# Three orderings in a two-FFN, one-attention block: input load queues, FFN bank waits, and the attention message behind the next block's score chain

### Which function is being tuned?

```python
# per batch item: x is [2048, 1024]
x = x + 0.5 * ffn(layernorm(x))
x = x + attn(layernorm(x))
x = x + 0.5 * ffn(layernorm(x))

def attn(x):                                   # W_q, W_k: [32, 1024]
    sim = x @ x.T / sqrt(1024)                 # strictly causal
    A = top-8 of each row of sim               # 0/1 adjacency
    score = where(A, (x @ W_q.T) @ (x @ W_k.T).T / sqrt(32), -1e9)
    msg = softmax(score) @ x
    blended = mix * x + (1 - mix) * msg
    return gelu(blended * gain + bias) * scale

def ffn(x):                                    # 8 experts, d_ff 2048, all computed
    w, idx = top-2 of softmax(x @ gate_w.T), renormalised
    x1 = silu(x @ w1[e].T); x3 = x @ w3[e].T
    return sum over the chosen e of w[e] * ((x1 * x3) @ w2[e].T)
```

### Which lines change?

Three things change.

1. Of the 8 input loads of 1 MB, the odd ones are issued from ScalarE's queue; before, all were issued from SyncE's.
2. In the FFN, the w1 matmuls of token tile j wait for bank j alone. Before, all waited for bank 3 and, at k = 0, for the last copy into `c_rep`.
3. In the attention, the loop body is cut into `emit_chain`, `emit_tp` (the transposes) and `emit_msg`. Message step S is emitted after the chain of block 4S+4 and ahead of that block's transposes. The steps inside each part are the same.

```diff
-                "sync", lambda s, c=c: s.dma_start(
+                "sync" if c % 2 == 0 else "scalar",
+                lambda s, c=c: s.dma_start(
                     out=self.x_fm[:, c * T:(c + 1) * T], in_=self.d_x[:, c]),
                 inc=f"Xx{c}"))
...
-                    g1 = self.bank_free[3]
-                    g1b = crep_ready if k == 0 else None
                     g3 = self.bank_free[7]
                     for j in range(NJ):
                         for c in range(NCH):
...
-                                waits=[xn_cj[c][j], tok_w1, g1, g1b],
+                                waits=[xn_cj[c][j], tok_w1, self.bank_free[j]],
...
+        for b in range(4 * ATTN_SB):
+            emit_chain(b)
+            if b % 4 == 0 and b > 0 and ATTN_MSG:
+                emit_msg(b // 4 - 1)
+            emit_tp(b)
+        if ATTN_MSG:
+            emit_msg(ATTN_SB - 1)
```

More of the change, by code:

```diff
@@ L701, in attention @@
         last_x = xn_tm_last
-        for S in range(ATTN_SB):
-            sc_top = 16 if S == 0 else 4 * (S + 1)
[L704 to L723, removed]
-                    ev = p.emit("scalar",
[L725 to L760, removed]
-                else:
[L762 to L810, removed]
-                             lambda v, W=W: v.reduce_max(
-                                 self.negmax, self.scorem[:, 0:W], axis=AX.X, negate=True),
-                             waits=sel_toks + [prev_exp], inc="VE")
-                texp = p.emit("scalar",
-                              lambda s, W=W: s.activation(
-                                  self.attnb[:, 0:W], self.scorem[:, 0:W], AF.Exp,
-                                  bias=self.negmax[:, 0:1], accum_out=self.rsum[:, 0:1]),
-                              waits=[trm, prev_rinv, prev_tp_last], inc="SC")
-                prev_exp = texp
-                tra = p.emit("scalar",
-                             lambda s: s.activation(self.rinv, self.rsum, AF.Ln),
-                             waits=[texp], inc="SC")
-                tri_ = p.emit("scalar",
-                              lambda s: s.activation(self.rinv, self.rinv, AF.Exp,
-                                                     scale=self.cvals[:, 3:4]),
-                              waits=[tra], inc="SC")
-                prev_rinv = tri_
-                tab = p.emit("vector",
-                             lambda v, W=W: v.tensor_scalar(
-                                 self.attnb[:, 0:W], self.attnb[:, 0:W],
-                                 self.rinv[:, 0:1], None, ALU.mult),
-                             waits=[tri_, prev_tp_last], inc="VE")
-                for sc in range(sc_top):
-                    sl = sc % 8
-                    if sc < npref:
-                        tt = self.tp(self.psT(sl),
-                                     self.attnb[:, sc * 128:(sc + 1) * 128],
-                                     self.identb,
-                                     waits=[tab, self.slot_free[sl % 2]], inc="PE")
-                        prev_tp_last = tt
-                        ev = p.emit("scalar",
-                                    lambda s, sc=sc, bb=bb, sl=sl: s.activation(
-                                        self.attnT[:, sc * TW + bb * 128:
-                                                   sc * TW + (bb + 1) * 128],
-                                        self.psT(sl), AF.Copy),
-                                    waits=[tt, self.attnT_free], inc="SC")
-                        self.slot_free[sl % 2] = ev
-                        attnT_sc = ev
-                    else:
-                        ev = p.emit("vector",
-                                    lambda v, sc=sc, bb=bb: v.memset(
-                                        self.attnT[:, sc * TW + bb * 128:
-                                                   sc * TW + (bb + 1) * 128], 0.0),
-                                    waits=[self.attnT_free], inc="VE")
-                        attnT_ve = ev
-            attnT_ready = attnT_sc
-            msg_last = None
-            if not ATTN_MSG:
-                last_x = attnT_ready
-                continue
@@ new lines, in attention, with emit_chain @@
+        st = {"prev_exp": prev_exp, "prev_rinv": prev_rinv,
+              "prev_tp_last": prev_tp_last, "prev_tth": prev_tth,
+              "prev_sel": prev_sel, "tab": {}, "attnT_sc": {}, "attnT_ve": {},
+              "last_x": last_x, "msg_last": None}
+        sim_free2 = [None, None]
+        def emit_chain(b):
+            simb = self.simb if b % 2 == 0 else self.simb2
+            jmax = b // 4
+            W = T if b == 0 else (jmax + 1) * TW
+            sim_ev = []
+            for j in range(jmax + 1):
+                bank = j % 2
+                tok = None
+                for c in range(NCH):
+                    tok = self.mm(ps[bank][:, :],
+                                  self.xn[:, c * T + b * 128: c * T + (b + 1) * 128],
+                                  self.xn[:, c * T + j * TW: c * T + (j + 1) * TW],
+                                  start=(c == 0), stop=(c == NCH - 1),
+                                  waits=[xn_cj[c][b // 4], xn_cj[c][j],
+                                         self.bank_free[bank]],
+                                  inc="PE" if c == NCH - 1 else None)
+                ev = p.emit("scalar",
+                            lambda s, j=j, bank=bank, simb=simb: s.activation(
+                                simb[:, j * TW:(j + 1) * TW], ps[bank][:, :],
+                                AF.Copy),
+                            waits=[tok, sim_free2[b % 2]], inc="SC")
+                self.bank_free[bank] = ev
+                sim_ev.append(ev)
+            td = p.emit("vector",
+                        lambda v, b=b, simb=simb: v.tensor_tensor(
+                            simb[:, b * 128:(b + 1) * 128],
+                            simb[:, b * 128:(b + 1) * 128], self.tri, ALU.add),
+                        waits=[sim_ev[-1], self.tok_consts, sim_free2[b % 2]],
+                        inc="VE")
+            tu = None
+            wmask = T if b == 0 else (jmax + 1) * TW
+            if (b + 1) * 128 < wmask:
+                tu = p.emit("vector",
+                            lambda v, b=b, wmask=wmask, simb=simb: v.memset(
+                                simb[:, (b + 1) * 128: wmask], NEGBIG),
+                            waits=[td], inc="VE")
+            wmax = (b + 1) * 128
+            t8 = p.emit("vector",
+                        lambda v, wmax=wmax, simb=simb: v.max(
+                            self.top8, simb[:, 0:wmax]),
+                        waits=[td, tu, st["prev_tth"]] + sim_ev, inc="VE")
+            p.emit("vector", lambda v: v.engine_nop())
+            tth = p.emit("vector",
+                         lambda v: v.tensor_scalar(self.thr, self.top8[:, 7:8],
+                                                   THRFLOOR, None, ALU.max),
+                         waits=[t8], inc="VE")
+            st["prev_tth"] = tth
+            if b == 0:
+                tmk = p.emit("vector",
+                             lambda v, W=W, simb=simb: v.tensor_single_scalar(
+                                 self.mask8[:, 0:W], simb[:, 0:W],
+                                 self.thr[:, 0:1], ALU.is_ge),
+                             waits=[tth, st["prev_sel"]], inc="VE")
+            else:
+                tmk0 = p.emit("vector",
+                              lambda v, W=W, simb=simb: v.tensor_single_scalar(
+                                  self.scorem[:, 0:W], simb[:, 0:W],
+                                  self.thr[:, 0:1], ALU.is_ge),
+                              waits=[tth, st["prev_sel"], st["prev_exp"]], inc="VE")
+                tmk = p.emit("vector",
+                             lambda v, W=W: v.tensor_scalar(
+                                 self.scorem[:, 0:W], self.scorem[:, 0:W],
+                                 -NEGMASK, NEGMASK, ALU.mult, ALU.add),
+                             waits=[tmk0], inc="VE")
+            sim_free2[b % 2] = tmk
+            jmaxb = b // 4
+            sel_toks = []
+            for j in range(jmaxb + 1):
+                bank = 4 + j % 2
+                tsc = self.mm(ps[bank][:, :],
+                              self.q_sb[:, b * 128:(b + 1) * 128],
+                              self.k_sb[:, j * TW:(j + 1) * TW],
+                              True, True,
+                              waits=[qk_ready, self.bank_free[bank]], inc="PE")
+                if b == 0:
+                    tse = p.emit("vector",
+                                 lambda v, j=j, bank=bank: v.select(
+                                     self.scorem[:, j * TW:(j + 1) * TW],
+                                     self.mask8[:, j * TW:(j + 1) * TW],
+                                     ps[bank][:, :],
+                                     self.negb[:, 0:1].broadcast_to((128, TW)),
+                                     add_drain=True),
```

(88 more changed lines are left out.)

### What does the profiler show before the change?

How to read it: one execution, slowest core, us unless ns; L and a number is a source line. 1 busy time by engine, 2 the same in 40 slices (tenths; PEclk the granted TensorE clock), 3 DMA queues, 4 the chain that set the end, 5 groups by cost and what they waited for, 6 DMA issues and landing times.

```text
span 6378.6 us, 69360 instructions; the slowest of 8 cores (6363.4 to 6378.6 us)
## 1 busy us (share of the span) xinstructions
PE 5843.8 (92%) x26222; PEld 2574.6 (40%) x26222; DVE 2274.3 (36%) x3841; ACT 851.9 (13%) x1540; POOL 346.0 (5%) x667
## 2 busy tenths in 40 slices
PE   3999999999999999995545499999999999999999
PEld 0444444444444444441212144444444444444444
DVE  4333333333333333333334433333333333333333
ACT  1111111111111111112222111111111111111111
POOL 0000000000000000000000000000000000000000
PEclk6999999999999999996667699999999999999999
DMA  2222222222222222220000022222222222222223
GB/s 60 34 36 39 38 40 40 40 33 38 39 38 39 37 38 37 39 38 0 0 1 0 0 36 35 39 37 40 40 40 35 35 39 37 39 38 39 37 39 84
DMA packets 95369, 222.73 MB, mean 35 GB/s; under 512 B 10820, under 2 KB 11076, under 8 KB 92996
## 3 DMA queue, kind: packets, MB, share of 16 engines
q0 software_dynamic: 92592, 201.52, 21.0%
q1 hardware_dynamic: 2452, 16.79, 0.7%
HBM read 411.34 MB, written 8.39 MB: 66 GB/s over the span
## 4 chain that ended last, share of the span: by engine, by line
PE 89%; DVE 5%; ACT 3%; issue 2%; DMA 0%; DVEq 0%; ACTq 0%; SPq 0%
PE ps L230 88%; DVE arena L398 1%; DVE xn L403 1%; PE ps L236 1%; ACT arena L332 1%; DVE arena L535 1%; DMA x_fm<-x 0%; DVE negmax L811 0%; ACT arena L815 0%; ACT arena L842 0%; DVE top L746 0%; ACT arena L686 0%; DVE arena L795 0%; DVE arena L763 0%; DVE arena L771 0%
## 5 line engine op out<-in xcount | busy, mean ns | idle before, releaser
L230 PE MATMUL ps<-xn,w1p 128*128 128x512 bf16 x8192 | 1840.1, 383 | 15.1 <-DVE arena L535 15.1
L230 PE MATMUL ps<-xn,w3p 128*128 128x512 bf16 x8192 | 1809.9, 379 | 0.0
L230 PE MATMUL ps<-arena,w2p 128*128 128x512 bf16 x8192 | 1773.3, 379 | 0.0
L590 DVE TENSOR_TENSOR arena<-ps,arena 128x512 bf16<-128x512 f32 x1024 | 708.4, 692 | 2348.9 <-PE ps L230 2348.7
L586 ACT ACTIVATE arena<-ps 128x512 bf16<-128x512 f32 x1024 | 611.6, 597 | 4643.2 <-PE ps L230 4643.1
L230 PEld LDWEIGHTS ps<-xn,w1p 128*128 128x128 bf16 x8192 | 808.3, 99 | 1006.4 <-issue 61.8
L230 PEld LDWEIGHTS ps<-arena,w2p 128*128 128x128 bf16 x8192 | 801.6, 98 | 966.5
L230 PEld LDWEIGHTS ps<-xn,w3p 128*128 128x128 bf16 x8192 | 801.3, 98 | 966.8
L635 DVE TENSOR_TENSOR x_fm<-x_fm,ps 128x512 f32<-128x512 f32 x1024 | 704.3, 688 | 1046.8 <-PE ps L230 1046.8
L596 DVE TENSOR_TENSOR arena<-arena 128x512 bf16<-128x512 bf16 x1024 | 435.8, 426 | 108.4 <-DVE arena L590 2.7
L550 POOL DMA_DIRECT2D w1p<-w x256 | 136.5, 533 | 3082.4 <-PE ps L230 3038.3
(11 more groups left out here) (109 smaller groups left out, 892.7 us busy)
## 6 DMA issues: line engine op xcount, KB each, us to landing
w1p<-w POOLq DMA_DIRECT2D x256, 256.0 KB, 4.0
w3p<-w POOLq DMA_DIRECT2D x256, 256.0 KB, 4.2
w2p<-w POOLq DMA_DIRECT2D x128, 512.0 KB, 8.0
x_fm<-x SPq DMA_DIRECT2D x8, 1024.0 KB, 20.8
y<-x_fm SPq DMA_DIRECT2D x8, 1024.0 KB, 5.0
wqt<-wq POOLq DMA_DIRECT2D x1, 64.0 KB, 3.3
wkt<-wk POOLq DMA_DIRECT2D x1, 64.0 KB, 9.1
gbt<-gb SPq DMA_DIRECT2D x1, 8.0 KB, 1.7
```

Of the source, the lines that this page charges most:

```text
L230: t.matmul(out, lhsT, rhs, start=start, stop=stop),
L590: lambda v, x3sl=x3sl, j=j: v.tensor_tensor(x3sl, ps[4 + j][:, :], self.c_rep[:, j * TW:(j + 1) * TW], ALU.mult),
```

### What were the times without the change?

| what | value |
|---|---|
| timed runs | 6682.62 and 7288.8 us, median 6985.71 us |
| profiled execution, its own time | 6380.82 us |
| its span on the slowest core | 6378.6 us (all cores 6363.4 to 6378.6) |
| TensorE matmul busy | 5843.8 us, 92% |
| VectorE busy | 2274.3 us, 36% |
| ScalarE busy | 851.9 us, 13% |
| chain that ended last | PE 89%, DVE 5%, ACT 3%, issue 2% |

### What did the forecast say?

TensorE was taken to bound the FFNs, most of the span; in the attention TensorE, VectorE and ScalarE take turns. Savings of 11 + 1 + 3 = 15 us gave 6682.62 - 15 = 6668 us, range 6340 to 7000 us.

### Did it help?

The kernel now needs 0.52% less time.

The changed kernel took 0.9948 of the time of the kernel before, 95% interval 0.993 to 0.9965. The profiled execution took 6343.35 us (its span 6341.8 us on the slowest core), against 6380.82 us (span 6378.6 us): about 37 us less. The medians over all executions, 6577.6 us (28 runs) against 6767.36 us (27 runs), can't be compared, since in many executions of either kernel the cores of one or both dies ran at a lower granted clock throughout; all comparisons here are of undisturbed executions or of the cores of an undisturbed die.

The account below looks back on a forecast made before the run.

Parts of the forecast that it names:

- 11 us from the FFN waits: Both FFNs, expert starts: only the third of three TensorE waits for c_rep copies goes, 11 us off for 16 experts.
- 1 us from the loads: Input loads at the start: 1 us off in the sum, from a second queue that can save 2 us at most.
- 3 us from the attention order: Attention, message steps 0 to 2 against the next block's chain: together about 3 us off.
- Faster and well within 2%: Whole kernel: 15 us off, 0.2%; chances 3% faster by over 2%, 95% within 2%, 2% slower by over 2%.
- 16 x 0.7 = 11 us: Both FFNs: the third wait of each expert, about 0.7 to 1.4 us, goes; 0.7 taken for 16 experts.
- 2 us at most: Input loads: TensorE's last wait for x was 1.46 us, so a second queue can save no more than 2 us.
- 5 us less, 3 us more and 1 us less: Attention, message steps 0, 1, 2: step 0 wins about 5 us, step 1 loses 3, step 2 wins about 1.
- two message chunks hide under the chain: Attention, message step 1: two chunks of matmuls hide under the chain; chunks are emptied after it, 8 x 3.01 = 24.1 us.
- predicted 6668 us: Whole kernel: the faster timed run less the gain, 6682.62 - 15 = 6668 us; range 6340 to 7000 us.

### Why was the prediction right or wrong?

The prediction said 15 us less (0.2%), as 11 us from the FFN waits, 1 us from the loads and 3 us from the attention order. The change brought about 37 us (ratio 0.9948, interval 0.993 to 0.9965). Faster and well within 2% was right; the size was too small by more than half.

- **Main cause.** The FFN bank waits carry the gain: with them alone changed, the kernel took 0.9944 of the time before (interval 0.992 to 0.9968), and with the other two parts alone 1.0004 (0.9984 to 1.0023). An expert start is the place where four small gate matmuls and their copies stand ahead of the first w1 matmuls. The 16 starts took 36.2 us less on the slowest core. 9.4 us of this are the wait itself (16 times 0.94 - 0.35 = 0.59 us). The other 27 us are falls of TensorE's clock to 1.2 GHz in the first w1 matmuls after a start: before, at 11 of the 14 starts that aren't the first of an FFN, after at none.
- **The step that failed: the term "16 x 0.7 = 11 us" for the FFN.** The prediction priced the shorter wait by its own length. As a count of the wait that was nearly right (9.4 us). It put the clock at an expert start at nothing: in 32 matmuls that had no wait at all, the granted clock read 0.50 and they took up to 9.7 us instead of 6.9. The FFN part of the change was worth about 36 us, not 11. The busy time of the w1 group showed it ahead of the result, 383 ns a matmul against 379 for the w3 group of the same shape and count, 1840.1 against 1809.9 us. That 30 us gap was in the page before, and the prediction didn't ask what it was.
- **Why the falls went.** Not simply since TensorE stood idle for less time. On the slowest core 8 of the 11 falls began before the wait that the change shortens. With four extra matmuls laid over that wait, less idle time was left than in the changed kernel, and 12 of 14 later starts still had a fall. With the long wait untouched and 2.81 us of extra matmuls in the middle of each expert but an FFN's first, so that starts followed at 337.94 us, 12 of 14 had none, and 39 us of extra work cost 11 us. With the short wait and 0.65 us of extra matmuls per expert, starts followed at 335.2 us instead of 334.54 and 6 of 14 falls came back, 1.7 us each. So the spacing of the expert starts decides most of it: the 0.59 us taken off each start happened to give a spacing that keeps every start at a place in time where the clock holds. This part of the gain is luck, and neither the change nor the prediction aimed at it. Whether the shorter wait also has a share of its own isn't separated. At about the spacing of before it had 6 falls of 1.7 us where the slowest core with the long wait had 11 of up to 2.8 us, but three of the eight cores with the long wait had, over one FFN, the same row of starts with and without a fall. That the place in time is what counts is inferred from these runs: each of them moved the spacing by adding matmuls, and with the long wait and 2.81 us of extra matmuls the first FFN still had two falls that this account did not expect.
- The Trainium skill, "TensorE: Matmul & The Clock Gate", section "A second HAM failure mode: psum-queue depth-cycling", tells of short idle times between matmul groups, caused by cycling through PSUM banks, that make the clock swing. The traces here agree in part: in the FFNs the clock fell only at starts, where TensorE waited 1.01, 0.23 and 0.94 us for the copies out of banks 0 and 1, but the same three waits passed without a fall at 12 of 14 starts at another spacing. Its section "What's actually happening" says that the clock's monitor runs free of the program, so that the same kernel sees different cold stretches from run to run. That fits the cores of the kernel before, which lost 13 to 26 us to falls at the 14 later starts in one and the same execution.
- **Loads.** The prediction took 1 us off for the second load queue, and 2 us at most. The sign was wrong. With two queues the first x matmuls started at 16.71 us instead of 10.25. The first expert started at 170.7 us in the median of the cores, against 166.6 us before, and against 167.8 us with the FFN waits alone changed: 3 to 4 us lost. The 16 DMA engines were already busy for 0.93 of the time from 4 to 8 us with one queue and for all of it with two. So a likely reason is that the first chunk shared them with the second; that wasn't tried by itself.
- **Attention.** The forecast for the three places where a message step meets the next block's chain (S = 0, 1, 2) was 5 us less, 3 us more and 1 us less. From the last transposes ahead of such a place to the similarity matmuls of block 4S+5, they measured 49.01, 49.64 and 58.29 us before and 45.05, 50.75 and 56.19 us after: 4.0 less, 1.1 more, 2.1 less. The reasoning held in the main: two message chunks hide under the chain, the other six don't, and VectorE and gelu set 3.02 us for a chunk in steps 1 and 2; in step 0, with 16 matmuls a chunk, TensorE sets it (96 matmuls in 22.57 us). But the stage as a whole kept nothing of it. From the first w3 matmul of the first FFN's last expert to the first gate matmul of the second FFN took 1130.4 us in the median of the cores both with the new order and, with the FFN waits alone changed, with the old one.
- **The level.** The predicted 6668 us started from the faster of two timed runs, 6682.62 us. Ten of the 27 executions of the kernel before took 6379 to 6386 us and twelve of the 28 of the changed one 6342 to 6344 us, as the profiled ones did. The profiled execution was the right base.

### What carries over to other kernels?

Compare the mean time of one matmul between groups of the same shape before pricing a wait: a few nanoseconds over thousands of matmuls are a clock that falls somewhere, and the granted clock read in stretches of 2 us shows where. An edit that takes 0.59 us off a recurring start can give back several times that through the clock (here 36 us for 9.4 us of wait), and as this depends on the spacing of the starts, a small edit far from them (here 0.65 us of extra matmuls) can bring the loss back. Don't count such a gain as a property of the edit before the spacing has been varied. Moving work so that it overlaps pays only for what the receiving engines can take: in message step 1, VectorE and gelu at 3.02 us a chunk, not the 1.89 us of matmuls, set the message.

### What did the hardware show that was not expected?

- TensorE's granted clock fell to 0.50 at starts whose longest idle time was 1.01 us, in a stage otherwise busy without a gap. Some falls began before the last wait, at 2189.0 us in the start shown; others came only after the w1 matmuls had been running again for about 1 us, with four matmuls laid over the last wait and also with the short wait (w1 from 5347.51 us, clock 0.59 in 5348 to 5350 us).
- Extra work can be nearly free: 39 us of matmuls added to the kernel before made its span 11 us longer, as they moved the expert starts to where the clock held.
- Falls fall into a rhythm. In the kernel before, the last starts follow each other at 337.93 us, each with a fall, on the slowest core. With the short wait they follow at 334.54 us, none with a fall, on all eight cores.
- The stage between the FFNs, taken from the last expert's first w3 matmul to the next FFN's first gate matmul, took 1134.8 us in the median of the cores before and 1130.4 us with the FFN waits alone changed, though the attention in it is the same; one core of the kernel before also took 1130.4 us. Differences of 4 us in that stage are no evidence for a change of order.
